# The start of the delta key stage: order of the first two units' products, of beta's sigmoids and of the first masking

## The diff under test

On TensorE the spread of the second token half's inverse deviation (`xo_inverse(e, 1)`) comes before all products of the first half of unit 1, where it stood behind four of its eight chunks. In the second half the two units still alternate for chunks 0 to 3; then unit 0's chunks 4 to 7 come together, and unit 1's behind them.
On ScalarE beta's sigmoids move from behind head 0's high half into head 1, between its copy of the accumulator and its Silu; their four transfers are issued behind head 1's high half, ahead of the store of head 0.
On VectorE the masking and reduction of head 0's Gram products move behind the low half of key 1.

```diff
@@ xo_dk_pe
             e.wait_ge(w_rdy, UNIT0["dk"] + 2)
-            part(0, 1, range(4))
             xo_inverse(e, 1)
-            part(0, 1, range(4, 8))
-            for k in range(KC):
+            part(0, 1, range(8))
+            for k in range(4):
                 for u in range(2):
                     part(1, u, [k])
+            for u in range(2):
+                part(1, u, range(4, KC))
@@ dk_act, beta_
                     e.activation(beta[part, :], bank(4)[part, 0:TOK // 4], ACT.Sigmoid, scale=1.0 / W_SCALE).then_inc(b_sg, 1)
+
+            def beta_store():
                 e.wait_ge(b_sg, 4)
@@ dk_act, head
                 split_next(e, "hi", "dk", h, par, i)
-                conv_act(e, "dk", h, par)
+                second = isinstance(h, int) and h == 1
+                conv_act(e, "dk", h, par, between=beta_ if second else None)
                 e.wait_ge(si, h + 1)
                 e.activation(chunk_of(KH, h), sv[par], ACT.Copy).then_inc(k_hi, 1)
-                if isinstance(h, int) and h == 0:
-                    beta_()
-                else:
+                if second:
+                    beta_store()
+                if not (isinstance(h, int) and h == 0):
                     store(h - 1, 1 - par)
@@ dk_dve, head
                 conv_dve(e, "dk", h, par)
-                if not (isinstance(h, int) and h == 0):
+                if not (isinstance(h, int) and h < 2):
 
                     stored[0] = (i - (1 - par)) * 16
                     gram(h - 1, 1 - par)
                 e.wait_ge(k_hi, h + 1)
                 e.tensor_tensor(chunk_of(KL, h), sv[par], chunk_of(KH, h), ALU.subtract).then_inc(k_lo, 1)
+                if isinstance(h, int) and h == 1:
+                    gram(0, 0)
```

## The computation

```python
k = jnp.einsum('sbh,hc->bsc', hidden_states, Wk)
k = short_conv_silu(k, conv_k)          # causal conv over 4 steps, then SiLU
k = k.reshape(b, s, NH, HD)             # 16 heads of 128
beta = jax.nn.sigmoid(jnp.einsum('bsh,hn->bsn', hs_bsh, Wb))
# delta rule, per head: v_pred = k_t S ; u = beta_t (v_t - v_pred) ; S = S + k_t^T u ; o_t = q_t S
```

## Where the time went without the edit

| what | value |
|---|---|
| time, median of 3 | 2497.05 us (2492.28 to 2499.9) |
| profiled execution's own time | 2493.31 us, span 2491.2 us |
| TensorE matmul busy | 2410.7 us, 97% |
| VectorE, ScalarE, GpSimd busy | 64%, 44%, 38% |
| mean granted TensorE clock | 0.990 |

### Its profile

How to read it: one execution, slowest core, us unless ns; L and a number is a source line. 1 busy time by engine, 2 the same in 40 slices (tenths; PEclk the granted TensorE clock), 3 DMA queues, 4 the chain that set the end, 5 groups by cost and what they waited for, 6 DMA issues and landing times.

```text
span 2491.2 us, 39558 instructions
## 1 busy us (share of the span) xinstructions
PE 2410.7 (97%) x15057; PEld 1161.0 (47%) x15057; DVE 1605.6 (64%) x1978; ACT 1097.5 (44%) x1472; POOL 947.2 (38%) x521
## 2 busy tenths in 40 slices
PE   7999998699999999989999999999999999999999
PEld 3333333355555544445554445555444444444444
DVE  6666667777777768366776667775116446666654
ACT  4212222466666656544445555564114333443422
POOL 4777777667667636610008505552003000000000
PEclk9999999799999999999999999999999999999999
DMA  4111112355555583211122214665112202222721
GB/s 148 36 54 36 54 44 97 104 121 112 120 115 116 118 243 126 102 44 42 48 54 53 59 42 90 127 124 109 51 43 110 85 26 77 89 76 97 262 85 60
DMA packets 297822, 224.25 MB, mean 90 GB/s; under 512 B 242304, under 2 KB 260736, under 8 KB 297344
## 3 DMA queue, kind: packets, MB, share of 16 engines
q1 hardware_dynamic: 279744, 219.59, 31.4%
q0 software_dynamic: 1088, 2.16, 0.6%
q10 hardware_dynamic: 16896, 1.18, 0.4%
HBM read 154.60 MB, written 17.96 MB: 69 GB/s over the span
## 4 chain that ended last, share of the span: by engine, by line
PE 56%; DVE 2%; ACT 1%; issue 1%; POOL 0%; DMA 0%; ACTq 0%; DVEq 0%; SPq 0%; POOLq 0%
PE ps L182 29%; PE ps L2608 17%; PE ps L2024 3%; PE ps L1569 3%; PE ps L395 2%; DVE arena L2013 1%; PE ps L1537 1%; PE ps L303 0%; PE ps L2197 0%; DVE arena L2247 0%; DVE ps L2238 0%; DVE wlo L172 0%; PE ps L414 0%; ACT arena L476 0%; ACT whi L141 0%
## 5 line engine op out<-in xcount | busy, mean ns | idle before, releaser
L182 PE MATMUL ps<-arena,whi 128*128 128x512 f16 x2880 | 743.6, 381 | 11.2 <-DVE arena L382 5.0
L182 PEld LDWEIGHTS ps<-arena,whi 128*128 128x128 f16 x2880 | 274.9, 98 | 373.9 <-issue 46.8
L182 PE MATMUL ps<-arena,wlo 128*128 128x512 f16 x1440 | 429.9, 380 | 0.0
L2608 PE MATMUL ps<-arena,whi 128*128 128x512 f16 x1344 | 399.7, 379 | 0.0
L844 DVE TENSOR_TENSOR arena<-ps,arena 128x1024 f32<-128x1024 f32 x192 | 221.2, 1214 | 84.3 <-PE ps L770 84.1
L890 POOL TENSOR_TENSOR arena<-arena 128x1024 f32<-128x1024 f32 x96 | 226.0, 2376 | 110.7 <-DVE arena L844 110.7
L2608 PE MATMUL ps<-arena,wlo 128*128 128x512 f16 x672 | 254.7, 379 | 0.0
L182 PEld LDWEIGHTS ps<-arena,wlo 128*128 128x128 f16 x1440 | 141.2, 98 | 171.2 <-issue 2.1
L2608 PEld LDWEIGHTS ps<-arena,whi 128*128 128x128 f16 x1344 | 131.5, 98 | 158.6
L2626 DVE SCALAR_TENSOR_TENSOR wlo<-arena,whi 128x1024 f16<-128x1024 f32 x84 | 102.9, 1225 | 133.8 <-ACT whi L2621 133.8
L1095 PE MATMUL ps<-arena 128*128 128x512 f16 x768 | 185.0, 385 | 3.0 <-DVE arena L995 2.8
(11 more groups left out here) (243 smaller groups left out, 3639.9 us busy)
## 6 DMA issues: line engine op xcount, KB each, us to landing
wst<-wstream SPq DMA_DIRECT2D x112, 512.0 KB, 3.3
arena<-wstream SPq DMA_DIRECT2D x76, 512.0 KB, 3.5
arena<-ctx SPq DMA_DIRECT2D x32, 512.0 KB, 3.9
t_s<-wst SPq DMA_DIRECT2D x56, 128.0 KB, 2.0
arena<-t_s SPq DMA_DIRECT2D x8, 896.0 KB, 8.7
arena<-abstream SPq DMA_DIRECT2D x16, 384.0 KB, 4.4
arena<-xT SPq DMA_DIRECT2D x8, 512.0 KB, 6.9
arena<-xT SPq DMA_DIRECT2D x2, 2048.0 KB, 8.3
```

The source lines that it names most:

```text
L182: mm = e.matmul(dst[:, c * HALF:(c + 1) * HALF], w, x[:, k0 + k, c * HALF:(c + 1) * HALF], start=(first and k == ks[0] and a == 0), stop=( ...
L2608: mm = e.matmul(bank(p), w[:, s, k * P:(k + 1) * P], forms[name][x][:, k, :], start=(k == 0 and a == 0), stop=(k == 7 and a == 2))
```

## Expected

TensorE was taken to bound the kernel, busy 97% of the span; 5.8 us saved at key 2's products, less possibly one half-clock stretch, summed to 4.2 to 5.8 us, about 5: 2492 us, range 2486 to 2497.5.

## Measured

The kernel needs nearly the same time, 0.26% less.

| | before | changed |
|---|---|---|
| median | 2493.91 us (9 runs) | 2487.54 us (9 runs) |
| lowest to highest | 2491.17 to 2499.90 us | 2486.44 to 2489.41 us |
| ratio, 95% interval | 1 | 0.9974 [0.9966, 0.9983] |
| span of the profiled execution | 2491.2 us | 2485.7 us |
| TensorE matmul busy | 2410.7 us | 2408.1 us |

The change takes 6.4 us off, 0.26%; by the interval 0.17 to 0.34%. A second set of nine runs of it had a median of 2488.02 us beside 2492.74 us for 17 other runs of the kernel before: 4.7 us less, 0.9977 [0.9967, 0.9987].

What follows compares the result with a forecast made beforehand.

Steps and rivals of the forecast that it cites:

- Unit 0 first: At TensorE's first idle: unit 0's last product moves three parts of three matmuls ahead, 1.94 us sooner.
- Sigmoids and transfers: ScalarE's next split loses sigmoids and four transfer issues, 4.8 us; sigmoids then hold Silu to about 1106.4, 6.1 us sooner.
- The masking behind the low half: Key 0's masking and reduction (3.1 us) hold up store and next split; key 2's chain moves up only 1.85 us.
- The sum of the waits: TensorE's products for key 2 start at 1124.5 instead of 1130.4, 5.8 us saved; key 1's near 1110.7 instead of 1116.8.
- The half clock: TensorE lost 1.6 us at half clock after each old idle; one such stretch may follow its wait for key 2.
- the new wait: TensorE reaches key 2 at 1122.4 while its chain is ready at 1124.4: a wait of 2 us.

## Afterwards

### Why the prediction was right, and what it mis-sized

**The cause of the gain.** TensorE stood idle twice at the start of the key stage, and the second of these, for key 1's low half, ended last. The change brings forward the chain that leads there: unit 0's end, the reading of its accumulator, the split of the next weights, the taps, Silu, the low half. TensorE's products of key 2 with itself came 6.2 us sooner; the key stretch, from the first product of units 0 and 1 to the first product of the queries' norms in the next stage, fell from 233.86 to 227.90 us, and the whole time by 6.4 us (0.9974, interval 0.9966 to 0.9983), in a second set of runs by 4.7 us. The prediction said 5.8 us at key 2's products and 2492 us in all, within 0.3%; 2487.54 us came out.

**Unit 0 first: 1.94 us, right.** Its products ended three chunks earlier and TensorE did not starve for the norm's second half: the chain shows the 60 products up to unit 0's last one in 12.96 us, 0.216 us each. With TensorE's new order alone the stretch fell by 1.89 us.

**Sigmoids and transfers: right, and both count.** The prediction took 4.8 us off the way to key 1's taps and added the sigmoids and two table loads to ScalarE behind its copy, where the taps hide all but a little of them: 0.6 us were reckoned, 0.32 us measured. With the sigmoids put back and only the transfers late the stretch was 2.5 us longer. The transfers' share was not run by itself; with the sigmoids in their old place and the transfers late, key 1's products began 1.9 us sooner than with TensorE's new order alone. Here the price of a table load matters: in these traces it is 1.28 us, and the sigmoid starts 0.01 us behind it. The Trainium skill ("ScalarE: Activation LUTs", section "What ACT_TABLE_LOAD costs") puts a switch at 1283 ns for the load and about 1380 ns for a drain, 2.66 us. The trace agrees with the first figure and shows no gap for the second, in either of the two loads around the sigmoids, so 1.28 us is the price here.

**The masking behind the low half: right, with its price.** In the kernel before the masking cost key 1's low half nothing: it ended at 1115.61 us, the high half at 1115.53. Once the sigmoids and transfers are out of the way it would: with the masking put back ahead, the low half began 2.76 us behind the finished high half, and the gain in the stretch was 3.66 instead of 5.96 us. In its new place the store and the next split wait for it (ScalarE computed nothing for 4.90 us, in which it only issued transfers), so that TensorE waits for key 2: 2.0 us were predicted, 1.86 us measured. The 2.0 was a small slip: key 1's products at 1110.7, and 13.5 us from there to key 2's less 1.6 us of half clock, make 1122.6 and not 1122.4 us for TensorE's arrival, so a wait of 1.8 to 1.9 us. That key 2's low half sets the end was shown with everything but TensorE's new order: letting the split go ahead of head 0's store took TensorE's wait for key 2 from 2.13 to 0.35 us and the stretch from 231.77 to 228.25 us.

**The sum of the waits: 0.3 us too small.** Both low halves came about 0.3 us sooner than the sum had them, key 1's products at 40.46 us behind the first product where 40.7 us were reckoned.

**The half clock: the term that was mis-sized.** The prediction gave up to 1.6 us back for a stretch at half clock behind the new wait, and so put its sum near 5 us. In both traces of the change the granted clock stayed at 1.00 behind a wait of 1.86 and 1.85 us. The term exists: with everything but TensorE's new order the wait was 2.13 us, the clock behind it 0.60 over 3.9 us, and 1.9 of 4.0 us gained were lost again. Whether half clock follows the wait of 1.86 us in some of the timed executions is not known: two were traced, and elsewhere in them it differed between equal waits (the section on the hardware). That it stayed away in both may be luck.

**Where half clock costs.** Not every such stretch does. With TensorE's order alone one went away and nothing came of it, as TensorE then waited 6.08 instead of 4.40 us for the same low half; with the sigmoids put back one was there and was hidden by the wait for key 2. It costs its 1.7 us only when no wait stands between it and the stretch in which TensorE sets the pace. So the parts do not add up in these traces: TensorE's order alone gave 1.9 us and the rest alone 2.1 us, together 6.0 us; the missing 1.9 us are the half clock behind key 2's wait in the trace of the rest alone.

**The level.** Part of the distance from 2492 to 2487.54 us is not the change's: the prediction subtracted 5 us from the 2497.05 us of three runs, while nine runs of the same kernel gave 2493.91 us. Those 3.1 of the 4.5 us are chance in the three runs, and the wide range took them in; taken from 2493.91, the sum would have given 2488.9 us. The difference itself was sized 5 us; 6.4 and 4.7 us came out in the two sets of runs, and 6.0 us in the stretch, a little above the 5.8 us of the sum without half clock.

**Not tried:** the earlier spread of the inverse by itself. In the trace of the change no product of the second token half waits. By the two traces that needs the earlier spread: in the kernel before, the low half of chunk 6 was ready 20.5 us behind the first product, and the new order multiplies that chunk at 19.6 us, so that without the earlier spread unit 0 would end some 0.9 us later. This is an estimate; no run shows it.

### What to carry to other kernels

Follow the chain past the wait that is removed: a piece of work that is kept off one critical chain (here the masking) becomes a gate of the next one as soon as something in order stands behind it, here a store ahead of the next weight split. Put a short foreign operation with its table loads where its engine waits for another engine anyway, and issue its transfers behind the work that others wait for. For effects of some microseconds in 2500, measure the distance between two marks on one engine in two traces: in two executions of the changed kernel it repeated to 0.02 us, where whole times of one kernel scatter by 3 us and more. Half clock in the stretch can still differ from one execution to the next, so look at the granted clock in it.

### What the hardware showed that was not expected

Behind the key stage, compared with the trace before, the first trace of the change gave 2.0 us back and the second gained 0.5 us. In both, and in the kernel before, GpSimd was solving the triangular systems, and one low-half split of VectorE ran long: a row of the timeline for the first and the second execution of the same changed kernel.

```profile
1347.62 3.17 DVE L168 TENSOR_TENSOR wlo<-wst,whi 128x1024 f16<-128x1024 f32 x1 [2.87 <-ACT wst L157]
```
```profile
1349.35 2.38 DVE L168 TENSOR_TENSOR wlo<-wst,whi 128x1024 f16<-128x1024 f32 x1 [2.87 <-ACT wst L157]
```

The median of this operation is 1.226 us. TensorE's wait behind it was 1.96 us in the first and 1.17 us in the second execution. Ten microseconds of the table of stretches show what followed, the first execution and then the second:

```profile
1360.00:1370.00 10.00, 9.88 (x59) 4.79 (x60) 7.77 (x8) 5.19 (x6) 9.37 (x9) 0.83 0.16 53
```
```profile
1360.00:1370.00 10.00, 8.94 (x62) 4.72 (x63) 7.34 (x7) 5.53 (x6) 9.31 (x9) 1.00 0.15 52
```

Half clock for a third of it in the one (0.83), none in the other. At this place, in the eight traces of this case, waits of 1.79 us and more were followed by half clock in all four that had them, and waits of up to 1.61 us in none of four; behind key 2, 1.85 and 1.86 us were not. So the length of the wait alone does not decide.

The same two executions show it more plainly some 1000 us ahead of the change, in code that it does not touch. These are waits of TensorE at matmuls of an earlier stage, the first execution and then the second:

```profile
60.35 2.69 PE L728 MATMUL ps<-arena 128*64 128x512 f32 x8 [2.23 <-POOL arena L890]
85.82 1.94 PE L728 MATMUL ps<-arena 128*64 128x512 f32 x8 [2.06 <-DVE arena L851]
```
```profile
61.18 1.94 PE L728 MATMUL ps<-arena 128*64 128x512 f32 x8 [2.24 <-POOL arena L890]
86.67 3.61 PE L728 MATMUL ps<-arena 128*64 128x512 f32 x8 [2.07 <-DVE arena L851]
```

The waits are equal to 0.01 us. The eight products took 2.69 us behind the wait of 2.23 us in the one, with a granted clock of 0.50 from 62 to 64 us, and 1.94 us at full speed in the other; behind the wait of 2.07 us it was the other way round (granted clock 1.00 from 86 to 90 us in the first, 0.50 from 88 to 90 us in the second). So whether half clock follows a wait of about 2 us differs between executions of one and the same kernel, and a single trace does not settle it for another. The Trainium skill ("TensorE: Matmul & The Clock Gate", section "What's actually happening") says of the slow matmuls at the start of a kernel that their number differs from run to run of the same kernel; these traces agree in that such a stretch does not keep its place. That the long split is due to GpSimd's work beside it was not tested.
